# Sixteen-head attention passes: each head of a pair on its own 64 rows, K stacked once and unmasked

### What does this kernel compute?

```python
scores = jnp.einsum('bqhd,bkhd->bhqk', Q, K) / np.sqrt(HEAD_DIM)
if mask is not None:
    scores = jnp.where(mask, scores, -jnp.inf)
attn = jax.nn.softmax(scores, axis=-1)
out = jnp.einsum('bhqk,bkhd->bqhd', attn, V).reshape(Bq, Tq, C)
return out @ wo + bo
```

### What does the change do?

In the 16-head passes the stacks are laid out anew: a head has 64 rows of the array, of which 48 hold the three terms and one or two the maximum and the penalty; heads h and h + 8 are a pair, on the upper and the lower 64 rows. The columns of the weights are permuted on the host so that one DMA per half and term makes the stack (six instead of twelve). K needs no mask by parity, so step KM is gone and the stack of K has half the size, in a buffer `k_wide` of its own that the first layer's K does not share. Step X has 8 parts per pass instead of 16; each takes two `misc` buffers and has four products of 256 columns instead of one of 512 in each of two parts. Step E has the same number of products, with 50 rows each, two side by side. ORDER, the merged order of steps, is a new one. The diff, cut to its core:

```diff
-USES = {"CT": 1, "XT": 1, "K0": 2, "Q0": 2, "V0": 2, "TP": 2, "K": 1, "Q": 1, "V": 1, "X": 1, "MT": 1,
+USES = {"CT": 1, "XT": 1, "K0": 2, "Q0": 2, "V0": 2, "TP": 2, "K": 1, "Q": 1, "V": 1, "X": 2, "MT": 1,
...
-KQ_OPS = {L0A: 0, L0B: 4, L1: 8, L2: 10, SA: 12, CA: 14}
-K_DMAS = {L1: 13, L2: 12, SA: 12, CA: 12}
-M_DMAS = {L1: 3, L2: 2, SA: 2, CA: 2}
-Q_DMAS = 13
+KQ_NO = {}
+for st in STEPS:
+    if st.kind in ("K0", "Q0", "K", "Q"):
+        before = sum(2 if kind in ("K0", "Q0") else 1 for kind, s, a in KQ_NO if s == st.s)
+        KQ_NO[st.kind, st.s, st.a] = before + 1
+K_DMAS = {L1: 8, L2: 6, SA: 6, CA: 6}
+Q_DMAS = {L1: 8, L2: 6, SA: 6, CA: 6}
+M_DMAS = 2
+ROWS = 48
...
-        k_st = [sb(f"k_st{s}", [P, H, S], F32R) for s in two]
+        k_st = [sb(f"k_st{s}", [P, PAIRS, S], F32R) for s in two]
+        k_wide = [sb(f"k_wide{s}", [P, PAIRS, S], F32R) for s in two]
...
+            for s in two:
+                for j in range(2):
+                    sp.dma_start(k_wide[s][64 * j + ROWS + 1:64 * j + ROWS + 2, :, :].bitcast(F32),
+                                 ones_row.bitcast(F32).unsqueeze(1).to_broadcast([1, PAIRS, S])).then_inc(ones_in, 16)
+            sp.wait_ge(ones_in, 16 * 4)
...
                     if st.kind == "K":
+                        wait_scores_read(sp, i, s, L0A if a == L1 else a)
+                        settle(sp)
+                        if a == L1:
+                            sp.wait_ge(pen_ready[s].sem, pen_ready[s].at(i, 3))
+                            for j in range(2):
+                                sp.dma_start(k_wide[s][64 * j + ROWS:64 * j + ROWS + 1, :, :].bitcast(F32),
+                                             pen1_row[s].bitcast(F32).unsqueeze(1).to_broadcast([1, PAIRS, S])
+                                             ).then_inc(k_dma[s].sem, 16)
+                        sp.wait_ge(kq_hi[s].sem, kq_hi[s].at(i, KQ_NO["K", s, a]))
+                        for term, part in ((0, K_HI), (1, K_HI), (2, K_LO)):
+                            if part == K_LO:
+                                wait_result(sp, i, "K", s, a)
+                            for j in range(2):
+                                at = 64 * j + 16 * term
+                                sp.dma_start(k_wide[s][at:at + 16, :, :].bitcast(F32), split(s, part)[:, j, :].bitcast(F32)
+                                             ).then_inc(k_dma[s].sem, 16)
+                    elif st.kind == "Q":
                         wait_scores_read(sp, i, s, a)
                         settle(sp)
                         if a == L1:
                             for j in range(2):
-                                sp.dma_start(k_st[s][96:128, j::2, :].bitcast(F32),
-                                             k_fixed[:, j:j + 1, :].bitcast(F32).to_broadcast([32, PAIRS, S])
-                                             ).then_inc(fix_dma[s].sem, 16)
-                        wait_result(sp, i, "K", s, a)
-                        for p4 in range(4):
-                            r = slice(32 * p4, 32 * p4 + 32)
-                            for term, part in enumerate((K_HI, K_HI, K_LO)):
-
-                                sp.dma_start(k_st[s][32 * term:32 * term + 32, 2 * p4::8, :].bitcast(F32),
-                                             split(s, part)[r].bitcast(F32)
-                                             ).then_inc(k_dma[s].sem, 16)
-                        if a == L1:
-                            sp.wait_ge(fix_dma[s].sem, fix_dma[s].at(i, 32))
-                            settle(sp)
-                            sp.wait_ge(pen_ready[s].sem, pen_ready[s].at(i, 3))
-                            sp.dma_start(k_st[s][98:99, :, :].bitcast(F32),
-                                         pen1_row[s].bitcast(F32).unsqueeze(1).to_broadcast([1, H, S])
-                                         ).then_inc(k_dma[s].sem, 16)
-                    elif st.kind == "Q":
-                        n = 3 if a == L1 else 2
-                        sp.dma_start(q_st[s][96:96 + n, :, :].bitcast(F32),
-                                     q_fixed[0:n, :].bitcast(F32).unsqueeze(1).to_broadcast([n, PAIRS, S])
-                                     ).then_inc(q_dma[s].sem, 16)
-                        sp.wait_ge(kq_hi[s].sem, kq_hi[s].at(i, KQ_OPS[a] + 2))
+                                sp.dma_start(q_st[s][64 * j + ROWS:64 * j + ROWS + 1, :, :].bitcast(F32),
+                                             ones_row.bitcast(F32).unsqueeze(1).to_broadcast([1, PAIRS, S])
+                                             ).then_inc(q_dma[s].sem, 16)
+                        sp.wait_ge(kq_hi[s].sem, kq_hi[s].at(i, KQ_NO["Q", s, a]))
                         for term, part in ((0, Q_HI), (2, Q_HI), (1, Q_LO)):
                             if part == Q_LO:
                                 wait_result(sp, i, "Q", s, a)
-                            for p4 in range(4):
-                                r = slice(32 * p4, 32 * p4 + 32)
-                                sp.dma_start(q_st[s][32 * term:32 * term + 32, p4::4, :].bitcast(F32),
-                                             split(s, part)[r].bitcast(F32)
+                            for j in range(2):
+                                at = 64 * j + 16 * term
+                                sp.dma_start(q_st[s][at:at + 16, :, :].bitcast(F32), split(s, part)[:, j, :].bitcast(F32)
                                              ).then_inc(q_dma[s].sem, 16)
-                    elif st.kind == "MT" and a >= L1:
+                    elif st.kind == "MT":
                         wait_result(sp, i, "MT", s, a)
                         for j in range(2):
-                            sp.dma_start(q_st[s][96 + j:97 + j, :, :].bitcast(F32),
-                                         neg_max_t[s][8 * j:8 * j + 8, :].bitcast(F32)
-                                         ).then_inc(m_dma[s].sem, 16)
-                        if a == L1:
-                            sp.dma_start(k_st[s][98:99, :, :].bitcast(F32),
-                                         q_fixed[0:1, :].bitcast(F32).unsqueeze(1).to_broadcast([1, H, S])
-                                         ).then_inc(m_dma[s].sem, 16)
+                            at = 64 * j + ROWS
+                            sp.dma_start(q_st[s][at:at + 2, :, :].bitcast(F32),
+                                         neg_max_t[s][H * j:H * j + H, :].bitcast(F32)).then_inc(m_dma[s].sem, 16)
...
-                for j in range(4):
-                    r = SLOT * j
-                    ins = mm(acc[r:r + SLOT, 0:S], v16(s)[:, kt, 4 * (n // QT) + j, :],
-                             probs[w][:, j // 2, j % 2, :], start=kt == 0, stop=kt == QT - 1,
-                             skip_group_check=True)
+                for j in range(2):
+                    for pp in range(2):
+                        r = SLOT * (2 * j + pp)
+                        ins = mm(acc[r:r + SLOT, 0:S], v16(s)[:, kt, PAIRS * j + 2 * (n // QT) + pp, :],
+                                 probs[w][:, j, pp, :], start=kt == 0, stop=kt == QT - 1, skip_group_check=True)
                 ins.then_inc(pv_done[w].sem, 1)
...
                         if n == 0:
                             wait_result(pe, i, "MT", s, a)
-                            pe.wait_ge(m_dma[s].sem, m_dma[s].at(i, 16 * sum(M_DMAS[x] for x in range(L1, a + 1))))
+                            pe.wait_ge(m_dma[s].sem, m_dma[s].at(i, 16 * M_DMAS * (a - L1 + 1)))
                         pe.wait_ge(exp_done[w].sem, exp_done[w].at(i, st.e // 2))
                         kt = n % QT
                         keys = slice(kt * P, kt * P + P)
-                        for h2 in range(2):
-                            if a == SA:
-                                mm(wide[w][:, h2, :, :], ident_b[:, :],
-                                   pen3_t[:, kt:kt + 1, :].to_broadcast([P, 2, S]),
+                        if a == SA:
+                            for j in range(2):
+                                mm(wide[w][:, j, :, :], ident_b[:, :], pen3_t[:, kt:kt + 1, :].to_broadcast([P, 2, S]),
                                    start=True, stop=False, skip_group_check=True)
+                        for pp in range(2):
+                            p = 2 * (n // QT) + pp
                             for j in range(2):
-                                p = 2 * (n // QT) + h2
-                                ins = mm(wide[w][:, h2, j, :], k_st[s][:, 2 * p + j, keys], q_st[s][:, p, :],
-                                         start=a != SA and j == 0, stop=True, skip_group_check=True)
+                                rr = slice(64 * j, 64 * j + ROWS + 2)
+                                ins = mm(wide[w][:, j, pp, :], k_wide[s][rr, p, keys], q_st[s][rr, p, :],
+                                         start=a != SA and pp == 0, stop=True, skip_group_check=True)
                         ins.then_inc(scores[w].sem, 1)
...
                     elif kind == "X":
```

(146 more changed lines are left out.)

15 lines of the change are left out of this document (6 added, 9 removed).

### What does the profiler show before the change?

The page is one execution under the profiler, slowest core; times in us unless marked ns, Lnnn a source line. Parts: engine busy times, 40 slices in busy tenths (PEclk is TensorE's granted clock), DMA queues, the critical chain, the costliest instruction groups (busy, mean ns, idle before and its releaser), DMA issues.

```text
span 7749.9 us, 113388 instructions
## 1 busy us (share of the span) xinstructions
PE 6491.7 (84%) x38532; PEld 4507.4 (58%) x38532; DVE 3719.1 (48%) x8554; ACT 3305.1 (43%) x6864; POOL 213.0 (3%) x492
## 2 busy tenths in 40 slices
PE   6888888888888888888888888888888888888888
PEld 4566565665656655566555665556655565555655
DVE  4445544454444544445444454544545445454444
ACT  3344443444444444444444444444444444444444
POOL 0000000000000000000000000000000000000000
PEclk9899998999999999999999999999999999999999
DMA  2111111111111111111111111111111101111011
GB/s 84 41 27 36 38 28 38 27 37 37 31 36 27 40 34 32 34 27 40 34 32 34 27 40 34 32 34 27 40 36 31 36 25 40 35 31 38 23 40 37
DMA packets 321593, 271.58 MB, mean 35 GB/s; under 512 B 70112, under 2 KB 319616, under 8 KB 320928
## 3 DMA queue, kind: packets, MB, share of 16 engines
q1 hardware_dynamic: 320928, 263.27, 13.8%
HBM read 31.04 MB, written 8.39 MB: 5 GB/s over the span
## 4 chain that ended last, share of the span: by engine, by line
PE 68%; DVE 10%; issue 8%; ACT 6%; SPq 4%; POOL 2%; DMA 2%; DVEq 0%; ACTq 0%; POOLq 0%
PE misc L565 29%; PE wide L655 6%; PE acc L590 6%; PE misc L740 5%; PE misc L573 4%; PE misc L685 3%; PE acc L627 3%; SPq L485 3%; PE wide L611 2%; DVE neg_max L991 2%; PE misc L707 2%; ACT probs L816 2%; PE wide L650 2%; PE misc L750 2%; DVE probs L1017 1%
## 5 line engine op out<-in xcount | busy, mean ns | idle before, releaser
L991 DVE TENSOR_REDUCE neg_max<-misc 128x2 f32<-128x512 f32 x2048 | 1294.1, 687 | 469.0 <-PE misc L740 463.5
L740 PE MATMUL misc<-k_st,q_st 128*128 128x512 f32 x2048 | 1032.9, 564 | 299.0 <-ACT k_st L867 70.2
L807 ACT ACTIVATE probs<-wide 128x1024 f32<-128x1024 f32 x768 | 781.5, 1028 | 611.2 <-PE wide L655 400.6
L655 PE MATMUL wide<-q_st,k_st 128*128 128x256 f32 x4096 | 830.6, 330 | 9.5 <-ACT probs L804 4.7
L740 PEld LDWEIGHTS misc<-k_st,q_st 128*128 128x128 f32 x2048 | 437.0, 227 | 583.9 <-issue 200.1
L655 PEld LDWEIGHTS wide<-q_st,k_st 128*128 128x128 f32 x4096 | 664.1, 203 | 146.6 <-issue 74.5
L590 PE MATMUL acc<-probs,v_aug 128*32 128x256 f32 x8192 | 600.6, 391 | 0.3
L573 PE MATMUL misc<-ident,rows 128*128 128x128 f32 x1536 | 266.2, 300 | 264.9 <-DVE rows L1051 125.2
L897 ACT ACTIVATE x_t<-misc,cols 128x256 f32<-128x256 f32 x384 | 195.5, 560 | 670.3 <-PE misc L573 670.3
L816 ACT ACTIVATE probs<-wide,top 128x256 f32<-128x256 f32 x1024 | 470.7, 479 | 24.6 <-DVE top L1007 24.6
L1007 DVE TENSOR_REDUCE top<-wide 128x2 f32<-128x512 f32 x512 | 329.2, 685 | 231.5 <-PE wide L611 230.8
(11 more groups left out here) (124 smaller groups left out, 10685.3 us busy)
## 6 DMA issues: line engine op xcount, KB each, us to landing
k_st<-inner SPq DMA_DIRECT2D x1536, 64.0 KB, 2.0
q_st<-inner SPq DMA_DIRECT2D x1536, 64.0 KB
k_st<-few_rows SPq DMA_DIRECT2D x64, 256.0 KB, 3.9
rows<-in_ctx SPq DMA_DIRECT2D x32, 256.0 KB, 2.8
y_t<-in_x SPq DMA_DIRECT2D x32, 256.0 KB, 3.0
out<-rows SPq DMA_DIRECT2D x32, 256.0 KB, 2.2
q_st<-neg_max_rows SPq DMA_DIRECT2D x256, 8.0 KB
mask<-in_mask SPq DMA_DIRECT2D x33, 64.0 KB, 6.3
```

Source lines behind the costliest of these rows:

```text
L655: ins = mm(wide[w][:, h2, j, :], k_st[s][:, 2 * p + j, keys], q_st[s][:, p, :], start=a != SA and j == 0, stop=True, skip_group_check=True)
L740: ins = mm(misc[b][:, :, :], q_st[s][:, p, qt * P:qt * P + P], k_st[s][:, 2 * p:2 * p + 2, :], start=a != SA, stop=True)
L807: ins = fn(probs[w][:, :, :, :], wide[w][:, :, :, :], ACT.Exp, scale=SCALE[a])
L991: ins = v.tensor_reduce(neg_max[s][:, qt, p:p + 9:8], misc[b][:, :, :], AX_X, ALU.max, negate=True)
```

### What were the times without the change?

| | |
|---|---|
| time, median of 3 | 7757.23 us (7740.73 to 7758.37) |
| profiled execution, its time and span | 7751.7 us, 7749.9 us |
| mean granted TensorE clock | 0.933 of full speed |
| TensorE, products busy | 6491.7 us (84%) |
| TensorE, weight loads (beside the products) | 4507.4 us (58%) |
| VectorE, ScalarE busy | 3719.1 us (48%), 3305.1 us (43%) |
| chain that ended last, by engine | PE 68%, DVE 10%, issue 8%, ACT 6%, SPq 4% |
| packets of the DMA queues | 321593, 271.58 MB |

### What was expected?

The prediction took TensorE to bound the kernel (84% of the span, 68% of the chain that ended last). Its sum was 7757 - 1100 saved + 350 coming back = about 7000 us, range 6700 to 7320.

### Did it help?

Slower: a run takes 9.8% more time than it did.

The changed kernel took 8522.85 us (median; 8516.44 to 8533.96) against 7757.8 us: a ratio of 1.0982, 95% interval 1.0963 to 1.1002. It is 10% slower. The profiled execution spans 8532.2 us (7749.9 before).

What follows compares the result with a forecast made beforehand.

Steps and rivals of the forecast that it cites:

- The two groups of products shrink by 1100 us: TensorE's score products for maxima and exponentials, 1863 us busy: two heads on separate row halves save 1030 to 1190, taken as 1100.
- A third of the saving, 350 us, comes back as idle time or a lower clock: Whole kernel: 350 us of the saving were expected to return as idle time or lower granted clock, already 0.86 in such stretches.
- VectorE's reductions stay, and later steps wait for buffers: Steps of the maxima: VectorE still reduces every score, 1294 us busy; each step takes two of three shared buffers.
- the forecast's rival: Steps of the maxima: 1024 steps each stop TensorE for two reductions, 1.4 ms minus 1.1 ms saved: about 8050 us; slower 0.05.
- The re-tuned order hides some of the waiting: Merged order of steps: it was to hide some of later steps' waiting for reductions; no size of its own.
- Half as many DMAs: Stacking: half as many DMAs per stack and K's own buffer were to allow K to be stacked earlier; no size given.
- The masking of K and its 70 us of waiting go: Masking step of K: it goes, and with it TensorE's 70 us of waiting for L867.

### Why was the prediction wrong?

The main cause is TensorE's granted clock. It fell to half speed in idle gaps of TensorE, in the kernel before too; when products of the 16-head passes use half of the array's rows, it then stays there about twice as long. In the kernel before, halving the rows of the maxima's products alone, with nothing side by side and no other edit, took it from 7767 to 8503 us and its clock from 0.933 to 0.844, while TensorE's idle time fell by 85 us; the stretches at half speed grew from 174 of 6.0 us in the mean to 208 of 12.7 us. In the changed kernel there are 205 of 14.0 us, and the clock is 0.832: 2867 us of the run at half speed, against 1038. With its products over 112 rows the clock was 0.890. Counted at full speed the changed kernel has 7099 us; at 0.890 they would take 7099 / 0.890 = 7976 us, 556 less. That is an estimate, and a high one, as waits for other engines do not shorten with TensorE's clock. The whole rows gave back only 129 us of it, since their products are more work (8397.4 x 0.890 = 7474 us counted at full speed).

Two further causes add to it: the new order of steps (with the old order alone, 324 us less) and the hold of a step on two of three buffers. With old order, 112 rows (none side by side) and one buffer waited for at a time the kernel took 7732 us, 0.995 of the kernel before: no loss is left beside these three. They don't add freely: undone in the sequence order, rows, buffers they gave 324, 135 and 332 us, but with the two buffers filled one after the other first (which also takes the two heads from beside each other) the time rose by 137.

- *The two groups of products shrink by 1100 us, at 82 ns per 64-row product as in the first layer.* Wrong in size. They shrank by 598 us: 726.4 / 4096 = 177 ns for the maxima's and 539.4 / 4096 = 132 ns for the exponentials'. Half speed is one part: four of the maxima's products in a row take 0.80 us at a clock of 0.50 and 0.51 us at 0.99. The other is the group's length: the first layer issues 12 such products in a row and still took 249.9 / 3072 = 81 ns each in the changed kernel; of the 16-head passes' products at full clock, four in a row took 0.50 us (125 ns each) and eight 0.76 us (95 ns). The Trainium skill, TensorEngine Tiling (Array Packing), Theoretical Speedup, promises up to 2x for contractions of 64 rows or fewer. The trace shows 1.5 to 1.6: four whole products in a row took 0.73 us and eight 1.19 us in the kernel before, at full clock too. The same page, Key Properties, says that changing the tiling mode drains TensorE, which would weigh more on groups of 4; no run here isolates that.
- *A third of the saving, 350 us, comes back as idle time or a lower clock.* This step failed. Idle time alone took back 394 us, and the work outside the two groups was busy 987 us longer (389 + 598), for which the forecast had only a share of its 350 us. The clock was thought of as a reaction to idle time in the changed stretches. The low stretches looked at did start in idle gaps, but what ends them was missing from the forecast: with half rows the clock stayed at 0.50 through 22.00 us of work without a gap, where in the kernel before it was back some 4 us after a gap. The unchanged work paid for it: the product with V went from 600.6 to 754.4 us. The Trainium skill, TensorE: Matmul & The Clock Gate, Part 1, says the gate is set by "how busy the PE has been recently". The falls in idle gaps agree with it (clock 0.72 and 0.69 in windows of 2 and 4 us without any work). Read as busy time in a profile, the return disagrees: the kernel with the maxima's products doubled was busy 85% at clock 0.805, the kernel before 84% at 0.933.
- *VectorE's reductions stay, and later steps wait for buffers.* Right, and the forecast's rival, steps that stop TensorE for their reductions, is at work: waits for the reductions ahead of the maxima's products and penalties are 384 us, and VectorE pauses 0.3 us per step where the clock is low. The rival's price, 1.4 ms of stopped TensorE, was over three times too high. Its total, 8050 us, lies nearer to the 8523 us measured than the forecast's 7000, but by luck: it has no term for the clock.
- *The re-tuned order hides some of the waiting.* Wrong. It exposes the stack of Q: 243 us of waiting for it, against 113 us in the kernel before and 7 us in the changed kernel with the old order. Half as many DMAs did not make stacking cheaper in the queue, as each packet became slower, but behind the old order the stack came in time.
- *The masking of K and its 70 us of waiting go.* Right, and small: that waiting is gone, and the kernel with the three causes undone gains 0.5%.

What stays open: what quantity the chip measures. Rows in use changed the clock in three comparisons (half rows in the kernel before; 112 rows in the changed kernel, with the new and with the old order). But every kernel with fewer rows also issues these products on one half of the array, among products of the whole array; whether it is the rows or this change of form that keeps the clock down, no run tells apart. The first layer's pairs of 64 rows kept the full clock in the changed kernel, and whether two halves side by side count as one whole was not tried. In the kernels with 112 rows the values differ as well; the kernel before with half rows computes the same function, and only the subtracted maxima differ a little.

### What carries over to other kernels?

Ahead of cutting the rows of a product, look at what its stretch leaves TensorE: where another engine sets the pace, a product of half the rows saves nothing there, and it may keep the clock low for everything around it. Compare span times clock as well as span: where the first falls and the second rises, the clock is the loss. When a clock is low, look for where it fell and for where it came back, as the two can have different causes. A step that needs two of three rotating buffers at once has no double buffering left, so change buffers, order and products one at a time.

### What did the runs show of the hardware?

- TensorE's clock can stand at half speed while TensorE is busy without a break: 0.50 over 22 us, all 22.00 busy, with products of 64 rows among products of 128.
- It fell in idle gaps in both kernels looked at closely (2.81 and 4.68 us), and the kernel before, the one with half rows and the changed one have 174, 208 and 205 stretches at half speed. Their mean length is not: 6.0, 12.7 and 14.0 us.
- 4096 more products of 48 rows lowered the mean clock, from 0.827 to 0.805.
- With stacking by half as many DMAs, each onto 16 partitions instead of 32, packets were slower. The queue's share of 16 engines over its packets is 0.138 x 16 x 7749.9 / 320928 = 53 ns per packet before and 0.197 x 16 x 8532.2 / 276402 = 97 ns after, with packets of much the same size (820 and 891 bytes in the mean). How much of this the 16 partitions account for is not shown, as the source's layout changed as well. With the old order TensorE waited 7 us for these DMAs ahead of the maxima's products.
